# Attention over a history of 200 keys on eight cores: the mask in one load or in two

## The diff under test

The mask's loads are made in two parts, each of four loads by quadrant. The first part, the columns of chunks 0 to 2, stands where the whole mask stood; the second, those of chunks 3 to 15, is issued in front of chunk 6's keys. The select of chunk 0 waits for the first part, that of chunk 3 for the second.

```diff
-MASK_AFTER = 5
+MASK_AFTER, MASK_FIRST = 5, 3
...
-        mask_loaded = sem("mask_loaded")
+        mask_loaded = [sem("first_mask_loaded"), sem("rest_mask_loaded")]
...
+            def load_mask(part, n0, n1):
+                for q in range(QUADS):
+                    sp.dma_start(mask_sb[32 * q:32 * q + R4 * PARTS, n0:n1, :],
+                                 mask[q * R4 * PARTS:(q + 1) * R4 * PARTS, n0:n1, :]).then_inc(mask_loaded[part], 16)
+
...
                 if i == MASK_AFTER:
                     sp.wait_ge(mask_cleared, 1)
-                    for q in range(QUADS):
-                        sp.dma_start(mask_sb[32 * q:32 * q + R4 * PARTS, :, :],
-                                     mask[q * R4 * PARTS:(q + 1) * R4 * PARTS]).then_inc(mask_loaded, 16)
+                    load_mask(0, 0, MASK_FIRST)
             for n in range(PIECES[-1][0] + 1, NCH):
+                if n == RING - 1:
+                    load_mask(1, MASK_FIRST, NCH)
...
-                    if n == 0:
-                        dve.wait_ge(mask_loaded, 16 * QUADS)
+                    if n in (0, MASK_FIRST):
+                        dve.wait_ge(mask_loaded[n > 0], 16 * QUADS)
```

## The program it belongs to

```python
q = broadcast(query[:, None, :], keys.shape)          # 2048 x 200 x 128
att = concat([q, keys, q - keys, q * keys], axis=-1)
h1 = relu(att @ W1 + b1)                              # 512 -> 64
h2 = relu(h1 @ W2 + b2)                               # 64 -> 64
scores = (h2 @ W3 + b3)[..., 0]
scores = where(mask == 0, -1e9, scores)               # mask: 2048 x 200, int32
weights = softmax(scores, axis=-1)
output = einsum('bs,bsd->bd', weights, keys)
```

## Baseline

| | before |
|---|---|
| time, median of 3 runs | 154.8 us (154.78 to 155.02) |
| profiled execution: its time / span of its slowest core | 154.84 us / 153.3 us |
| spans of the 8 cores | 151.2 to 153.3 us |
| TensorE busy | 120.0 us, 78% |
| VectorE busy | 129.7 us, 85% |
| ScalarE busy | 95.4 us, 62% |
| GpSimd busy | 54.0 us, 35% |
| moved by DMA | 27.57 MB, mean 180 GB/s |
| TensorE's waits for keys | 7.4 us in 3 waits, the longest 5.2 us |
| VectorE's wait for the mask | 3.1 us, once |
| score matmuls (L434) in the chain that ended last, from 58 us on | at 58.14, 65.62, 73.10, 80.57 us |

### Profiler output for the unedited kernel

How to read it: one execution, slowest core, us unless ns; L and a number is a source line. 1 busy time by engine, 2 the same in 40 slices (tenths; PEclk the granted TensorE clock), 3 DMA queues, 4 the chain that set the end, 5 groups by cost and what they waited for, 6 DMA issues and landing times.

```text
span 153.3 us, 5030 instructions; the slowest of 8 cores (151.2 to 153.3 us)
## 1 busy us (share of the span) xinstructions
PE 120.0 (78%) x1291; PEld 58.9 (38%) x1291; DVE 129.7 (85%) x692; ACT 95.4 (62%) x261; POOL 54.0 (35%) x102
## 2 busy tenths in 40 slices
PE   5477760999569898989989898989898989876350
PEld 1043520544225354444435353535353535322110
DVE  1799972968998989898988889898989898988893
ACT  0238632557619494949494949494949585854794
POOL 7699999996970000000000000000000000003593
PEclk9968999569999999999999999999999999999555
DMA  4899999999999584838493949494920000000000
GB/s 90 173 286 316 209 110 300 367 305 324 335 331 319 215 254 180 261 169 257 177 287 148 267 167 277 172 293 155 317 97 0 4 4 0 4 0 2 4 0 17
DMA packets 3722, 27.57 MB, mean 180 GB/s; under 512 B 576, under 2 KB 832, under 8 KB 1984
## 3 DMA queue, kind: packets, MB, share of 16 engines
q1 hardware_dynamic: 3552, 27.22, 58.1%
q10 hardware_dynamic: 144, 0.04, 0.1%
HBM read 27.13 MB, written 0.13 MB: 178 GB/s over the span
## 4 chain that ended last, share of the span: by engine, by line
DVE 28%; issue 21%; PE 21%; DMA 13%; ACT 4%; SPq 4%; DVEq 3%; POOL 2%; ACTq 1%; POOLq 0%
DVE junk L549 13%; DMA ring<-keys 13%; PE ps L400 10%; PE ps_b L434 7%; DVE rest L529 3%; DVE middle L533 3%; DVE nmax L519 3%; PE ps_b L449 3%; DVE high L525 3%; ACT pr L326 2%; POOL h L288 2%; SPq L225 2%; DVEq L548 2%; DVE we L483 2%; SPq L229 2%
## 5 line engine op out<-in xcount | busy, mean ns | idle before, releaser
L549 DVE SCALAR_TENSOR_TENSOR junk<-ring,ps_b 128x200 f32<-128x200 f32 x238 | 73.0, 357 | 4.6 <-PE ps_b L449 4.4
L310 ACT ACTIVATE h<-ps,bias 128x200 f32<-128x200 f32 x128 | 46.3, 431 | 31.3 <-PE ps L400 30.7
L400 PE MATMUL ps<-ring,we 128*64 128x200 f32 x512 | 57.3, 358 | 9.3 <-DMA ring<-keys 7.4
L400 PEld LDWEIGHTS ps<-ring,we 128*64 128x64 f32 x512 | 34.8, 143 | 27.2 <-issue 23.0
L272 POOL TENSOR_SCALAR we<-par,w_key 128x168 f32<-128x168 f32 x64 | 36.1, 666 | 0.0
L320 ACT ACTIVATE h<-ps,par 128x400 f32<-128x400 f32 x64 | 34.4, 591 | 1.7 <-PE ps L412 1.4
L264 POOL COPY sc<-neg 128x200 f32<-128x200 f32 x16 | 5.7, 359 | 82.2 <-ACT pr L326 82.1
L412 PE MATMUL ps<-h,par 64*64 64x400 f32 x256 | 30.8, 532 | 0.2 <-ACT h L320 0.2
L449 PE MATMUL ps_b<-parts,sel 32*128 32x200 bf16 x246 | 22.9, 255 | 5.9 <-DVE junk L549 4.1
L434 PE MATMUL ps_b<-h,w_sb 128*32 128x200 f32 x240 | 13.3, 337 | 9.3 <-DVE junk L549 9.3
L449 PEld LDWEIGHTS ps_b<-parts,sel 32*128 32x128 bf16 x246 | 7.5, 93 | 32.9 <-issue 32.9
(11 more groups left out here) (34 smaller groups left out, 48.8 us busy)
## 6 DMA issues: line engine op xcount, KB each, us to landing
ring<-keys SPq DMA_DIRECT2D x13, 1600.0 KB, 9.0
ring<-keys SPq DMA_DIRECT2D x4, 800.0 KB, 16.8
ring<-keys SPq DMA_DIRECT2D x4, 400.0 KB, 7.8
mask_sb<-mask SPq DMA_DIRECT2D x4, 150.0 KB
par<-params SPq DMA_DIRECT2D x1, 256.0 KB, 3.8
out<-out_t SPq DMA_DIRECT2D x2, 64.0 KB, 4.7
par<-params ACTq DMA_DIRECT2D x1, 37.0 KB, 4.0
```

The costliest lines, as they stand in the source:

```text
L310: ins = nc.scalar.activation(h1[:, t % 2, j, u * S:(u + 1) * S], ps_1[k % 2][:, u * S:(u + 1) * S], ACT.Relu, bias=bias1[:, 2 * k + u:2 * ...
L400: mm = pe.matmul(ps_1[k % 2][half * H:(half + 1) * H, u * S:(u + 1) * S], we[:, r, :], ring[:, n % RING, i * S:(i + 1) * S], start=True, s ...
L549: nc.vector.scalar_tensor_tensor(out=junk[:, m % JUNK, :], in0=ring[:, n % RING, i * S:(i + 1) * S], scalar=1.0, in1=bank[:, j * S:(j + 1) ...
```

## Timing with the edit

The edit saved 3.3% of the run time.

With the mask in two loads the kernel takes 150.04 us (median of 5 runs) beside 155.02 us (median of 5 runs) of the kernel before. The ratio is 0.9669, with a 95% interval of 0.9629 to 0.9709: 3.3% faster, or 5.1 us of 155 us, with 4.5 to 5.8 us by the interval. Now and then an execution is slower while one die has a lower granted clock (157.76 us here, cores 2 and 3 at 0.81); the ratios leave such executions out, the medians don't.

The account below looks back on a forecast made before the run. The prediction took VectorE, fed through one queue of key loads, as the bound. Waits of 3.15 and 1.24 us made 4.4 us, with 0.3 us of short waits 4.7 us: 150.1 us, range 149.0 to 151.8 us.

Parts of the forecast that it names:

- The load costs 4.9 us beyond its bytes: Key-load queue: 13/16 of the mask's 4.9 us excess and 1.8 us for bytes goes, about 5.4 us; chunk 2's keys near 21.3.
- VectorE's first select gains its wait of 3.15 us: VectorE before chunk 0's select at 25.03 us: mask lands near 19, VectorE is busy until 21.88, minus 3.15 us.
- The 1.24 us before chunk 1's select go too: VectorE's idle 1.24 us before chunk 1's select at 34.06 us, waiting for TensorE, goes as TensorE begins over 5 us earlier.
- Short waits behind it give 0.3 us: Some short waits on broadcasts just behind chunk 1's select may go too: 0.3 us, raising 4.4 to 4.7 us.
- TensorE's 5.18 us and its clock don't count in full: TensorE's 5.18 us wait for chunk 2's first keys and its return from half clock count only partly; VectorE becomes the limit.
- The lead is kept: From 58 us on each chunk takes 7.48 us in the chain, so a lead gained early is kept.
- The rest of the mask lands near 42 us: Remaining 500 KB, about 5.4 us behind chunk 5's keys, is there near 42 us, ahead of chunk 3's select near 48.
- The way to 155.3 us: Second load, slowed by key loads, lands after 53 us; chunk 3's select waits over 5 us; slower by over 0.2%: 0.04.

## Looking back

### Why the time fell, and why the prediction of it held

The main cause is the form of the mask's load. 614 KB were written to 12 neighbouring partitions of each quadrant, and while that ran the queue gave 74 to 192 GB/s in place of 333, for 8 us, right in front of the keys that TensorE wanted next and of the first select that VectorE had to make. With only 3/16 of it in that place, 5.0 us went from the median (155.02 to 150.04 us). With the whole mask kept in its place, but written to partitions 9 apart, 4.5 us went (154.86 to 150.36 us): the place in the queue and the bytes cost next to nothing, the choice of partitions cost nearly all.

The Trainium skill, "SBUF — State Buffer", section "Door 1: The DMA port swizzle", says that DMA reaches SBUF through 16 ports, chosen by bits 2 to 4 and 6 of the partition number, at 27.2 GB/s each. An estimate by that page: 12 neighbours at the start of a quadrant reach 3 ports, 82 GB/s, and 614 KB then take 7.5 us if the four loads go one after another. The trace agrees with the length, about 8 us of poor rate, and the run with partitions 9 apart, which by the page's table reach 12 ports, agrees with the direction. An estimate for 12 ports is 326 GB/s; measured were 230 to 243 GB/s on the slowest core. No trace shows a port, so the runs show that the choice of partitions is the cause, and not that it works through the ports.

The prediction's steps, one by one:

- *The load costs 4.9 us beyond its bytes, and 13/16 of 6.7 us, 5.4 us, leaves the front of the queue.* Held, as far as the traces show. Core 5, the slowest core before and the one from which all the forecast's figures came, ran at 307 to 355 GB/s through that stretch, and chunk 2's keys were there when TensorE asked for them at 20.47 us. Their own landing, forecast for 21.3 us, was under 20.5 us there, so 0.8 us sooner at least; that may be the early start told in the next step.
- *VectorE's first select gains its wait of 3.15 us.* It gained 4.14 us. The other 0.98 us doesn't come from the change: the parameters, loaded ahead of everything that it moved, landed that much sooner in that execution (VectorE's first use of them at 3.98 against 4.96 us). Core 7 bears this out: there the parameters came 0.46 us later than before, the wait had been 4.55 us, and the select gained 4.11 us.
- *The 1.24 us before chunk 1's select go too, since TensorE starts over 5 us earlier.* Held: the lead grew by 1.23 us, from 4.14 to 5.37 us.
- *Short waits behind it give 0.3 us, 4.7 us in all.* By chunk 2's select the lead had grown by another 0.44 us. Without the 0.98 us of the parameters the sum is 4.8 us. On core 7 the lead in the end, 4.2 us, is 4.6 us with the 0.46 us of its parameters added.
- *TensorE's 5.18 us and its clock don't count in full, as VectorE becomes the limit.* Held: 5.0 us went, though TensorE was rid of its wait of 5.18 us and of over 1 us more, spent at half clock behind it. Cutting the select's wait alone isn't enough. With both parts of the mask loaded early and only the select's wait cut, the time was 153.71 us: the select came 4.4 us sooner on the slowest core, and all of it went into a wait for TensorE, which stood 6.46 us for keys and came back at half clock. With the whole mask behind chunk 2's keys it was 158.19 us, against 155.0 us before: there the keys were early, and the select waited 8.4 us. A smaller first load gives both at once, early keys and an early select. Early keys with the select's wait left as it was weren't tried, so how the 5.0 us divide between the two stays open.
- *The lead is kept, since each chunk takes 7.48 us from then on.* Held on core 5: 5.43 us at chunk 4's select, 5.8 us at chunk 15's. Core 7 gave back 1.1 us by chunk 4's and kept the rest.
- *The rest of the mask lands near 42 us, ahead of chunk 3's select near 48 us, and nobody waits.* Held: the poor stretch lay at 35 to 41 us, chunk 3's select ran at 46.68 us without a wait on core 5. With the second load left out the kernel took 150.28 us, so it costs nothing measurable. The way to 155.3 us, a second load slowed past 53 us, didn't come about; it had some 5 us of room.

Measured by medians the gain is 5.0 us, forecast 4.7 us. The time was 150.04 us against a forecast of 150.1 us; part of that closeness is chance, since the spans of single cores improved by 3.3 to 5.7 us in the two profiled executions and the slowest is another one now. On that one, core 7, the lead fell from 4.86 us at chunk 2's select to 3.79 us at chunk 4's, while its matmuls ran at a granted clock of 0.50 (1.2 GHz) from 42 to 44 us; TensorE had had 0.89 us of matmuls from 38 to 40 us and waited 1.35 us for VectorE, not for keys. That wasn't forecast, and it was seen only, not tested by itself. With the second load left out two other cores fell to 0.50 near 36 to 38 us, so the dip doesn't need that load.

### What to carry to other kernels

Divide the bytes of a load by the rate in its own stretch of the trace before asking what it costs: here 2% of all bytes kept the queue at a poor rate for 8 us. Let a load into few neighbouring partitions stand where nobody waits for what is behind it, cut to the part that is needed first; or spread its partitions, where the layout allows it. And where two engines stand on the same late queue, ask what a move does to both: an early select with late keys gave 0.9 us in place of 5, and early keys with a select 5 us later cost 3 us.

### What the runs showed of the hardware

The rate of four loads of 12 rows of 12,800 B hangs on the target partitions: the queue gave 74 to 192 GB/s with the rows on neighbours, its keys included, and near 237 GB/s with the rows 9 apart (both on core 5). With the same bytes in 128 rows it gave 272 GB/s and more. The DMA share doesn't tell them apart: it read 0.80 to 1.15 in the poor stretch and 0.91 to 1.07 in the spread one, and only the GB/s beside it show how little moves. And TensorE came back at the lower clock level (0.50, 1.2 GHz) from a stand of 5.18 us before the change and of 6.46 us with both parts early: 16 matmuls took 2.93 us in place of 1.57, which adds over 1 us to such a wait. After a stand of 2.83 us, on core 3 with both parts early, the same 16 took 1.57 us.
